# Two attentions with a side chain: the residual sum and the inversion one head later

## The chip, the cores and the metric

The kernel runs on one core of a Trainium2 chip. The metric is the device time of one execution in microseconds; times given as a median are over several executions. The engines are TensorE (PE; its weight loads are PEld), VectorE (DVE), ScalarE (ACT), GpSimd (POOL) and SyncE (SP), each with its own instruction queue that is worked in order; they meet through semaphores.

## The reference, cut to what matters

Eight sequences of 333 tokens (256 image, 77 text) of width 256 go through a token mixer and two layers of attention and experts. The parts around the change are these, for each sequence:

```python
h = h + attn(layernorm(h))                 # 16 heads of 16, softmax over 333 keys (layer 1: causal)
xf = layernorm(h)
# layer 0: softmax gate over 64 experts, top 6, and a shared expert
# layer 1: gate over 8 experts, top 2, and a shared expert
y = shared(xf)                             # (silu(xf @ w1) [* (xf @ w3)]) @ w2
h = h + y + experts(xf, chosen, weights)
```

The attention's softmax takes the maximum of each row of scores away before the exponential. The layernorm in front of the experts takes mean and variance over 256 values of each token, and an inverse square root.

## The kernel before, in words

The program has seven phases one after the other: token mixer, projections of layer 0, attention 0, experts 0, projections of layer 1, attention 1, experts 1. The two attention phases are one function, `attention_beside` (line 712), called with another side class each: `OutputRouteShare0` (line 1061) and `OutputRouteShare1` (line 1373).

**Tiles.** A sequence's 333 tokens are three tiles of 111 (NT = 3). A head's scores are three tiles of 111x333 in PSUM (`a_ps`); attention 1, which is causal, uses 111, 222 and 333 of the columns.

**The attention proper.** It is a software pipeline over sequences and heads, written out by hand in the same order on every engine. In iteration `it` there are 16 heads h. TensorE does for head h, in this order (`batch`, line 917): the shifted scores of sequence it-1 (`shifted_scores`, L876, and in attention 1 the mask L880), two tiles; one step of the group of four heads behind (`times_values` L896 or `turn_outputs` L907); the third tile of the shifted scores; the plain scores of sequence `it` (`scores`, L863), which need the maxima of the head before, since there is one PSUM buffer for them; and then the side work. ScalarE takes the exponentials of the shifted scores (L953). VectorE (`batch`, line 1030) does for head h: every fourth head the division by the row sums (`normalize`, L1024, L1026), the maxima (`maxima`: in attention 1 first the mask L991, then three reductions L997), in heads 7 and 15 the split of the maxima of a half into three bf16 parts (`cut_maxima`, L1006 to L1014), and then the side work. SP stores the parts and loads them back as rows of the stacked queries, which the next iteration reads. Iterations run from 0 to 10. Maxima and plain scores exist in iterations 0 to 7, shifted scores in 1 to 8.

**The side work.** `beside` (line 764) hangs the rest of the layer on the heads: for sequence it-2 the slots k = 0 to 11 on the heads h = k + 4, and for sequence it-3 the slots 12 to 15 on the heads 0 to 3. So sequence 0 has its slots 0 to 11 in iteration 2, and sequence 7 in iteration 9; sequences 0 to 5 have them beside maxima, sequences 6 and 7 have not. Class constants say which step sits in which slot (lines 1067 and 1379). In their order:

- TURN_ATT and OUT (RANK too in attention 0): transposes of the attention's output and the output projection, on TensorE and ScalarE, in slots 0 to 2.
- SUM, on VectorE: the residual sum h += p (L1287, L1616), three `bn_stats` (L1291, L1620), three `bn_aggr` (L1297, L1626).
- INVERT, on POOL: variance plus epsilon and a power (L1157, L1159; L1487, L1489). It waits for the statistics.
- NORM, on VectorE: three normalizations to `a_r_rows` (L1306, L1635). It waits for POOL's result.
- TURN_X, on TensorE: six transposes of these rows (L1197, L1532), then a copy on ScalarE (L1251, L1580). It waits for NORM.
- LOGITS, UP, DOWN and the steps that choose experts follow. In attention 1 the logits (L1538) and the first up-projection (L1506) are in slot 7, two more in slot 8.

POOL also sends the chosen tokens to the experts' buffers by indirect DMAs, `scatter` (L1146 in attention 0, 18 for each sequence, L1476 in attention 1, six). In attention 0 six of them are in slots 13 to 15, and the other twelve run over slots 0 to 11 of the next sequence, behind the step INVERT of the same slot; in attention 1 all six are in slots 13 to 15. POOL's queue is in order, so an inversion stands behind the scatters of the earlier slots.

VectorE's queue is in order too. For head 7 (slot 3) it is: division, maxima, split, SUM. For head 8: maxima, and so on.

Of the kernel before, what the change touches and what calls it, by code (L numbers as in the profile page):

```python
# [1060 lines left out]
class OutputRouteShare0:  # L1061
# [2 lines left out]
    SLICES = 16  # L1064
    VECTOR_STEPS = 29
    POOL_STEPS = 1
    TURN_ATT, RANK, OUT, SUM, INVERT, NORM, TURN_X, LOGITS, UP, DOWN, PLACE, SHARE = 0, 1, 2, 3, 4, 6, 7, 8, 9, 12, 13, 14

    def __init__(self, io):
        self.io = io  # L1070
# [302 lines left out]
class OutputRouteShare1:  # L1373
# [2 lines left out]
    SLICES = 16  # L1376
    VECTOR_STEPS = 22
    POOL_STEPS = 1
    TURN_ATT, OUT, SUM, INVERT, NORM, TURN_X, LOGITS, CHOOSE, GATES, PLACE, DOWN, SHARE = 0, 1, 3, 4, 5, 6, 7, 8, 9, 11, 12, 15
    UP = {7: (0,), 8: (1, 2), 9: (3, 4), 10: (5, 6), 11: (7,)}  # L1380
    MC = HID // 128

# [1090 lines left out]
```

How the kernel before makes its waits and increments, by code:

```python
    def wait(self):  # L87
        self.eng.wait_ge(self.sem, self.base + self.k)
# [96 lines left out]
        @block.sync  # L185
        def _(sp):
            def load_x(n):
                sp.dma_start(xs[n][0:F, :, :], io["x"][n:n + 1].rearrange("a c h l -> (a c) h l")).then_inc(x_loaded[n], 16)
            load_x(0)
            for dst, src in early_loads:
                sp.dma_start(dst, src).then_inc(early, 16)
            load_x(1)
            for dst, src in middle_loads:
                sp.dma_start(dst, src).then_inc(middle, 16)
            for n in range(2, B):
                load_x(n)
            for dst, src in late_loads:
                sp.dma_start(dst, src).then_inc(late, 16)
            sp.wait_ge(ids_set, 5)
            for n in range(B):
                sp.wait_ge(biased, n + 1)
                for c, p0, j, q0, rows in runs:
                    sp.dma_start(t.h[q0:q0 + rows, NT * n + j, :], image[n % 2][p0:p0 + rows, c, :]).then_inc(placed[n % 2], 16)
                sp.dma_start(block_of(t.disp0, n), empty[:, :, :]).then_inc(t.sem.prefilled, 16)
            for u in range(2):
                sp.wait_ge(placed[u], per_image * (B // 2))
            sp.wait_ge(late, 16 * len(late_loads))
            clear_sums(sp, t)
# [3 lines left out]
            def project_inputs(n):  # L215
                pe.wait_ge(x_loaded[n], 16)
                pe.wait_ge(ones_set, n + 1)
                for c in range(IT):
# [14 lines left out]
            def mix(n):  # L234
                pe.wait_ge(ekv_dve, IT * (n + 1))
                for j in range(IT):
```

## Time and profile before

| | us |
|---|---|
| runs of the kernel before, median of 3 | 2111.22 |
| lowest and highest | 2107.78, 2119.34 |
| the profiled execution | 2118.45 |
| its span in the trace | 2116.6 |
| TensorE busy | 1762.2 (83%) |
| VectorE busy | 957.0 (45%) |
| ScalarE busy | 601.7 (28%) |
| GpSimd busy | 579.7 (27%) |

All times of single instructions are from the profiled execution, in us from the start of its span. Attention 0 runs from about 244 to 722, attention 1 from about 1130 to 1694. In a row of the timeline there are the start, the time taken, the engine, the line, the operation, what it writes and reads and how many instructions are merged; the bracket is the idle time of that engine just before, and what ended it. The granted clock is 1.00 for 2.4 GHz and 0.50 for 1.2 GHz.

### The profile page before, as it was taken

Reading aid. Unit: us, or ns where it says so; the run is one execution under the profiler, and the core shown is the slowest. Engines: PE = TensorE matmul, PEld = TensorE weight load, DVE = VectorE, ACT = ScalarE, POOL = GpSimd, SP = SyncE. Lnnn points to the kernel's source line nnn. Section 1 sums busy time; section 2 is a strip of 40 time slices with the busy share of each in tenths; the row PEclk is TensorE's granted clock in tenths of the full one; section 3 lists DMA queues with packets and bytes.
Section 4 is the critical chain, followed back from the end, with each engine's and each line's share of the span. In section 5 each row is a group of like instructions: output and inputs, shape, how many; then the busy total and the mean of one; then the engine's idle time right before and its main releaser. Section 6 shows DMA issues by size and latency. Waiting matters only on the chain. (4 is left out here: it accounts for less than half of the span.)

```text
span 2116.6 us, 37255 instructions
## 1 busy us (share of the span) xinstructions
PE 1762.2 (83%) x10211; PEld 1248.5 (59%) x10212; DVE 957.0 (45%) x2867; ACT 601.7 (28%) x1426; POOL 579.7 (27%) x512
## 2 busy tenths in 40 slices
PE   8938789999997369994784988889889768999997
PEld 6724345555553258882441565656656557888886
DVE  5625567777763213332765766565663301111111
ACT  1113154444453012221330433333334111111111
POOL 2332101445455544442321010111011301222122
PEclk9955579889897679996885688898889889999999
DMA  4347634544410069994683333313210176555554
GB/s 105 135 156 135 122 40 52 65 45 54 43 16 9 9 173 270 272 264 97 114 147 80 38 43 43 60 42 57 38 22 22 30 252 207 173 173 160 163 174 107
DMA packets 207365, 222.75 MB, mean 105 GB/s; under 512 B 58513, under 2 KB 181795, under 8 KB 198718
## 3 DMA queue, kind: packets, MB, share of 16 engines
q1 hardware_dynamic: 157230, 199.35, 38.5%
q0 software_dynamic: 50064, 22.52, 7.5%
q8 instruction: 36, 0.59, 0.1%
q14 instruction: 35, 0.29, 0.0%
HBM read 159.61 MB, written 78.57 MB: 113 GB/s over the span
## 5 line engine op out<-in xcount | busy, mean ns | idle before, releaser
L953 ACT ACTIVATE a_probs<-a_pt 111x333 f32<-111x333 f32 (+2 forms) x768 | 280.8, 402 | 390.6 <-PE a_pt L880 218.3
L997 DVE TENSOR_REDUCE a_nmax<-a_ps 111x1 f32<-111x333 f32 (+2 forms) x768 | 292.8, 439 | 76.6 <-PE a_ps L863 66.9
L863 PE MATMUL a_ps<-kst,qst 96*111 (+3 forms) x768 | 219.7, 364 | 65.3 <-DVE a_nmax L997 41.2
L1146 POOL DMA_INDIRECT disp<-a_r_row_now,a_r_slots x144 | 195.6, 1358 | 207.2 <-issue 158.3
L876 PE MATMUL a_pt<-qst,kst 99*111 (+3 forms) x768 | 225.0, 338 | 24.0 <-ACT a_probs L953 15.2
L876 PEld LDWEIGHTS a_pt<-qst,kst 99*111 (+1 forms) x768 | 109.6, 146 | 170.0 <-issue 98.3
L2191 PE MATMUL e_ph<-e_xT,e_w 128*128 128x128 f32 x1568 | 188.5, 279 | 16.8 <-DMA e_w<-in_ew 16.1
L2191 PEld LDWEIGHTS e_ph<-e_xT,e_w 128*128 128x128 f32 x1568 | 182.1, 194 | 30.3 <-issue 24.9
L863 PEld LDWEIGHTS a_ps<-kst,qst 96*111 (+1 forms) x768 | 108.8, 149 | 136.8 <-DVE a_nmax L997 46.1
L2203 PE MATMUL e_py<-e_w2s,e_g 128*128 x784 | 181.0, 385 | 0.0
L2305 POOL DMA_INDIRECT out<-e_y,e_who x49 | 75.8, 1547 | 340.8 <-DVE e_y L2281 337.6
L2267 DVE COPY e_who<-e_x 128x1 uint32<-128x1 uint32 x49 | 7.5, 154 | 333.4 <-DMA out<-e_y,e_who 311.0
L2203 PEld LDWEIGHTS e_py<-e_w2s,e_g 128*128 128x128 f32 x784 | 146.3, 191 | 20.0
L2248 ACT ACTIVATE e_g<-e_ph 128x512 f32<-128x512 f32 x98 | 58.5, 597 | 305.8 <-PE e_ph L2191 305.8
L896 PE MATMUL a_po<-a_probs,a_values 111*32 111x333 f32 (+2 forms) x1536 | 144.6, 452 | 0.0
L1476 POOL DMA_INDIRECT disp<-a_r_row_now,a_r_slots x48 | 66.5, 1386 | 259.7 <-issue 259.7
L1916 POOL DMA_INDIRECT sum<-e_y,e_who x64 | 98.6, 1540 | 116.0 <-DMA sum<-e_y,e_who 90.4
L1801 PE MATMUL e_ph<-e_xT,e_w 128*88 128x128 f32 x1024 | 125.3, 276 | 0.0
L1801 PEld LDWEIGHTS e_ph<-e_xT,e_w 128*88 128x88 f32 x1024 | 116.4, 159 | 1.4 <-issue 0.3
L991 DVE TENSOR_TENSOR a_ps<-a_ps,a_after 111x333 f32<-111x333 f32 x128 | 65.4, 511 | 96.0 <-PE a_ps L863 92.9
L1506 PE MATMUL a_r_p<-a_r_xT,a_r_sw 128*128 128x333 f32 x256 | 91.2, 500 | 0.0
L1566 PE MATMUL a_r_p<-a_r_sw,a_r_g 128*111 128x256 f32 x384 | 88.7, 382 | 1.2 <-DVE a_r_g L1661 1.2
(291 smaller groups left out, 2501.2 us busy)
## 6 DMA issues: line engine op xcount, KB each, us to landing
e_w<-in_ew SPq DMA_DIRECT2D x49, 1024.0 KB, 5.6
e_w<-in_w SPq DMA_DIRECT2D x64, 352.0 KB
qst<-split SPq DMA_DIRECT2D x192, 83.2 KB
kst<-split SPq DMA_DIRECT2D x192, 83.2 KB
e_w<-in_w SPq DMA_DIRECT2D x64, 176.0 KB
disp<-empty SPq DMA_DIRECT2D x8, 1284.0 KB, 8.6
e_x<-disp SPq DMA_DIRECT2D x64, 160.5 KB, 4.7
e_w2s<-in_ew SPq DMA_DIRECT2D x8, 1024.0 KB, 7.7
```

The source lines that it names most:

```text
L863: nc.tensor.matmul(p_s[:, j, 512 - w:512], qst[0:KROWS, ds(n % ring, 1), h, TP * j:TP * j + TP].rearrange("p a n -> p (a n)"), kst[0:KROWS ...
L876: mm = nc.tensor.matmul(p_t[:, bank, q0:S], kst[:, ds(n % ring, 1), h, TP * i:TP * i + TP].rearrange("p a n -> p (a n)"), qst[:, ds(n % ri ...
L896: mm = nc.tensor.matmul(p_o[VW * a:VW * a + VW, first_key(i):S], values[half][:, i, h % NHALF, :], probs[h % (2 * NGROUP)][:, i, first_key ...
L953: nc.scalar.activation(probs[h % (2 * NGROUP)][:, i, q0:S], p_t[:, (NT * h + i) % n_banks, q0:S], ACT.Exp).then_inc(exp_made, 1)
L997: nc.vector.tensor_reduce(nmax[:, j, h:h + 1], p_s[:, j, 512 - w:512], AX_X, ALU.max, negate=True).then_inc(s_max, 1)
L1146: self.nc.gpsimd.indirect_dma_start(t.disp0, bass.IndirectOffsetOnAxis(ap=self.slots[:, j, k:k + 1], axis=0), self.row_now[:, j, :], None, ...
L1506: mm = self.nc.tensor.matmul(self.p[:, c % 2, 0:S], self.sw1[:, i, 128 * c:128 * c + 128], self.xT[:, i, :], start=(i == 0), stop=(i == 1))
L1566: mm = nc.tensor.matmul(self.p_three[:, j, :], self.g[:, c, TP * j:TP * j + TP], self.sw2[:, c, :], start=(c == 0), stop=(c == MC - 1))
L1801: mm = nc.tensor.matmul(p_h[w][u % 2][:, m, :], w13[u][:, c, I0 * w + IC * m:I0 * w + IC * m + IC], xT[u % 2][:, c, :], start=(c == 0), st ...
L1916: nc.gpsimd.indirect_dma_start(t.sum0[u % 2], bass.IndirectOffsetOnAxis(ap=who[u][:, 0:1], axis=0), y[u][:, :], None, bounds_check=T + PAD ...
L2191: mm = nc.tensor.matmul(p_h[m][:, k, :], w1[u][:, c, h0:h0 + 128], xT[u][:, c, :], start=(c == 0), stop=(c == 1))
L2203: mm = nc.tensor.matmul(p_y[u][:, 0:D], g[u][:, m, :], w2s[:, ds(e, 1), m, :].rearrange("p a n -> p (a n)"), start=(m == 0), stop=(m == MC ...
```

## The change

Two lines of constants. In attention 0, SUM goes from slot 3 to 4 and INVERT from 4 to 5; NORM (6) and TURN_X (7) stay. In attention 1, SUM goes from 3 to 4, INVERT from 4 to 5 and NORM from 5 to 6; TURN_X stays in slot 6. The change is described as "residual sum one head on with statistics and inversion behind it; first half's maxima split three heads on". This is the whole diff:

```diff
@@ class OutputRouteShare0 @@
     SLICES = 16
     VECTOR_STEPS = 29
     POOL_STEPS = 1
-    TURN_ATT, RANK, OUT, SUM, INVERT, NORM, TURN_X, LOGITS, UP, DOWN, PLACE, SHARE = 0, 1, 2, 3, 4, 6, 7, 8, 9, 12, 13, 14
+    TURN_ATT, RANK, OUT, SUM, INVERT, NORM, TURN_X, LOGITS, UP, DOWN, PLACE, SHARE = 0, 1, 2, 4, 5, 6, 7, 8, 9, 12, 13, 14
@@ class OutputRouteShare1 @@
     SLICES = 16
     VECTOR_STEPS = 22
     POOL_STEPS = 1
-    TURN_ATT, OUT, SUM, INVERT, NORM, TURN_X, LOGITS, CHOOSE, GATES, PLACE, DOWN, SHARE = 0, 1, 3, 4, 5, 6, 7, 8, 9, 11, 12, 15
+    TURN_ATT, OUT, SUM, INVERT, NORM, TURN_X, LOGITS, CHOOSE, GATES, PLACE, DOWN, SHARE = 0, 1, 4, 5, 6, 6, 7, 8, 9, 11, 12, 15
```

## Rows read from the trace of the kernel before

**Rows 1.** Stage windows of the attentions: busy us by engine, clock, DMA share, GB/s
```profile
244.00:722.00 478.00, 428.00 (x2312) 233.38 (x2310) 309.61 (x907) 202.55 (x480) 188.69 (x160) 0.84 0.32 39
1130.00:1694.00 564.00, 488.77 (x3015) 330.29 (x3014) 324.77 (x1054) 177.69 (x512) 83.81 (x83) 0.84 0.24 41
```

**Rows 2.** Timeline of VectorE, attention 0, around one SUM
```profile
485.79 0.95 DVE L1287 TENSOR_TENSOR h<-h,a_r_p 111x768 f32 x1 [0.16 <-DVE a_mturned L1014]
...
488.39 2.53 DVE L997 TENSOR_REDUCE a_nmax<-a_ps 111x1 f32<-111x333 f32 x6
492.11 1.33 DVE L997 TENSOR_REDUCE a_nmax<-a_ps 111x1 f32<-111x333 f32 x3 [1.19 <-PE a_ps L863]
```

**Rows 3.** Timeline of TensorE, the same place: scores of heads 9, 10
```profile
489.02 1.15 PE L863 MATMUL a_ps<-kst,qst 96*111 x3 [1.99 <-DVE a_nmax L997]
...
491.59 1.04 PE L863 MATMUL a_ps<-kst,qst 96*111 x3
```

**Rows 4.** Timeline of TensorE, attention 0, scores of head 9 in another batch
```profile
435.38 1.33 PE L863 MATMUL a_ps<-kst,qst 96*111 x3
```

**Rows 5.** Timeline of VectorE, attention 1, around one SUM
```profile
1420.69 0.95 DVE L1616 TENSOR_TENSOR h<-h,a_r_p 111x768 f32 x1 [0.16 <-DVE a_mturned L1014]
...
1423.29 0.49 DVE L991 TENSOR_TENSOR a_ps<-a_ps,a_after 111x333 f32<-111x333 f32 x1
...
1425.50 0.51 DVE L991 TENSOR_TENSOR a_ps<-a_ps,a_after 111x333 f32<-111x333 f32 x1 [0.71 <-PE a_ps L863]
1426.05 0.98 DVE L997 TENSOR_REDUCE a_nmax<-a_ps 111x1 f32<-111x111 f32 x3
1426.94 1.29 DVE L1635 TENSOR_SCALAR a_r_rows<-h,a_r_mv,a_r_rstd 111x256 f32 x3
```

**Rows 6.** Timeline of TensorE, the same place: scores of head 9, transposes
```profile
1424.24 1.22 PE L863 MATMUL a_ps<-kst,qst 96*111 x3 [3.11 <-DVE a_nmax L997]
...
1428.29 1.00 PE L1532 MATMUL a_r_p<-ident,a_r_rows 111*128 111x111 f32 x4 [0.59 <-DVE a_r_rows L1635]
```

**Rows 7.** Windows in attention 0's low-clock stretches, one for each batch
```profile
331.50:337.00 5.50, 5.50 (x29) 4.21 (x21) 4.00 (x11) 2.19 (x7) 0.50 (x1) 0.50 0.93 121
375.50:388.50 13.00, 12.94 (x55) 6.10 (x54) 9.88 (x28) 5.73 (x14) 9.70 (x10) 0.50 0.27 50
430.00:443.00 13.00, 13.00 (x56) 6.45 (x56) 10.17 (x30) 5.28 (x13) 9.26 (x9) 0.50 0.32 38
491.50:494.50 3.00, 3.00 (x13) 2.36 (x13) 2.39 (x7) 1.93 (x5) 2.39 (x3) 0.50 0.40 76
536.00:549.00 13.00, 13.00 (x57) 6.52 (x57) 10.18 (x31) 5.28 (x13) 9.77 (x10) 0.50 0.36 41
597.50:600.00 2.50, 2.50 (x12) 2.00 (x11) 2.14 (x6) 1.68 (x5) 1.89 (x3) 0.50 0.05 1
```

**Rows 8.** Timeline of VectorE, attention 0, SUM of two more batches
```profile
432.16 0.95 DVE L1287 TENSOR_TENSOR h<-h,a_r_p 111x768 f32 x1 [0.17 <-DVE a_mturned L1014]
...
537.84 0.95 DVE L1287 TENSOR_TENSOR h<-h,a_r_p 111x768 f32 x1 [0.16 <-DVE a_mturned L1014]
```

**Rows 9.** Timeline of POOL, attention 0, last scatter before an inversion
```profile
642.67 1.35 POOL L1146 DMA_INDIRECT disp<-a_r_row_now,a_r_slots  x1 [0.30 <-issue]
```

**Rows 10.** Timeline of VectorE, attention 0, NORM of the last two batches
```profile
645.38 1.68 DVE L1306 TENSOR_SCALAR a_r_rows<-h,a_r_mv,a_r_rstd 111x256 f32<-111x256 f32 x3 [5.72 <-POOL a_r_rstd L1159]
...
693.22 1.67 DVE L1306 TENSOR_SCALAR a_r_rows<-h,a_r_mv,a_r_rstd 111x256 f32<-111x256 f32 x3 [5.61 <-POOL a_r_rstd L1159]
```

**Rows 11.** Windows in attention 1's low-clock stretches, two batches
```profile
1423.50:1440.00 16.50, 14.57 (x72) 10.50 (x73) 8.15 (x24) 4.20 (x12) 1.62 (x3) 0.50 0.51 63
1491.50:1505.00 13.50, 12.24 (x64) 9.11 (x64) 6.87 (x19) 3.94 (x11) 0.50 (x1) 0.50 0.67 77
```

**Rows 12.** Timeline of VectorE, attention 1, SUM of the next two batches
```profile
1487.32 0.95 DVE L1616 TENSOR_TENSOR h<-h,a_r_p 111x768 f32 x1 [0.16 <-DVE a_mturned L1014]
...
1553.14 0.95 DVE L1616 TENSOR_TENSOR h<-h,a_r_p 111x768 f32 x1 [0.16 <-DVE a_mturned L1014]
```

## Prediction, made before the changed kernel was run

> **What bounds the kernel now.** I read the stage windows first, then the timeline of each engine around the two edited slots, then the granted clock. The two attentions take 478 and 564 us, and TensorE is busy 428 and 489 of them [rows 1]: a stage of many small waits, with TensorE's order of work as its frame. VectorE can break that frame: it makes the row maxima without which TensorE may not overwrite the scores.
>
> In attention 0, head 7, VectorE does in one run the maxima of head 7, their split, the residual sum with its statistics, and then the maxima of heads 8 and 9, late and back to back (six reductions from 488.39 [rows 2]). From the start of the sum to the next maxima it is 488.39 - 485.79 = 2.60 us. TensorE stands still for 1.99 us for the maxima of head 8 [rows 3], and VectorE in turn waits 1.19 us for the scores of head 10. That is a batch whose clock is still at 2.4 GHz. In a batch that is at 1.2 GHz by then, TensorE is so slow that the scores of head 9 start with no wait in the row [rows 4].
>
> Attention 1 has the same place with a longer stall, 3.11 us, and a second wait right behind it: the transposes of the normalized rows wait for VectorE [rows 5, 6].
>
> **The change, part by part.** The words speak also of a split of the maxima three heads on. The diff has no such line: the split stays at heads 7 and 15, and costs nothing new. Four numbers move: the sum goes from slot 3 to 4 (head 7 to 8), the inversion from 4 to 5 (head 8 to 9), in attention 1 the normalization from 5 to 6 (head 9 to 10). TensorE's TURN_X stays, in slot 7 of attention 0 but in slot 6 of attention 1, where it now shares its head with the normalization. No instruction is added or removed and the moved steps issue no DMA, so SP's queue sees nothing; POOL's queue does, see below. Each attention has eight batches in this stage: six (iterations 2 to 7) with maxima beside them, and two (iterations 8 and 9) without.
>
> *Attention 0, six batches with maxima.* New order on VectorE: maxima 8, sum, maxima 9, maxima 10. From the old start of the sum as zero: maxima 8 end at 1.33, the sum at 1.33 + 2.60 = 3.93, the first reduction of head 9 at 3.93 + 0.44 = 4.37. TensorE starts the scores of head 10 behind that, at about 4.5; before it started them at 491.59 - 485.79 = 5.80 [rows 2, 3]. VectorE's 1.19 us wait goes, its chain is about 1.1 us earlier. What stalls next is TensorE before head 10, some 1 us instead of 1.99 before head 9. This holds in the batches whose clock is high at the sum. The stretches at 1.2 GHz tell which [rows 7]: three begin behind a stall (331.5, 491.5, 597.5), three before the sum (375.5, 430, 536). In the second kind I cost the gain at nothing; TensorE's slow matmuls hide it. So -1.1 x 3 = -3.3 us; if the second kind gains as much, the bound is -6.6, and above it is 0.
>
> The clock: batch 485.79 to 537.84 took 52.05 us with a low stretch of 3.0 us, batch 432.16 to 485.79 took 53.63 with 13.0 [rows 2, 7, 8], or 1.58 / 10.0 = 0.16 us for each us at the low level. The three short stretches (5.5 + 3.0 + 2.5 = 11.0 us) follow the stall; if they vanish with the stall, that is -1.8 us, and if they stay, 0. I take the middle, -0.9.
>
> *Attention 0, the two last batches.* VectorE has no maxima there, so the sum is not later. But POOL is: it works through its scatters, one every 1.35 + 0.30 = 1.65 us [rows 9], and the inversion waits in the queue behind them; VectorE waits 5.72 and 5.61 us for it [rows 10]. One slot later means one scatter more ahead of the inversion, +1.65 us each, with TensorE's transposes waiting at the end of it: +3.3 us. Lower bound 0, if the later slots have slack; the chain here is bare, so I take all. In the six others POOL waits for the statistics and nothing is added.
>
> *Attention 1, six batches with maxima.* Before: sum, maxima 8, wait 0.71, maxima 9, normalize, transposes. From the sum's start the transposes come at 1428.29 - 1420.69 = 7.60 us [rows 5, 6]. Now: maxima 8, sum, maxima 9, wait, maxima 10, normalize. One group of maxima is 1427.03 - 1425.50 = 1.53 us. So 1.53 + 2.60 + 1.53 + 0.71 + 1.53 = 7.90, less the 0.1 by which the rows overlap, plus 1.35 from normalize to transposes = 9.15. TensorE stalls 1.8 us before the scores of head 10 and 2.9 us before the transposes, where it stood 3.11 and 0.59 before: the total grows by about as much. What is behind it (ScalarE's copy, turned outputs, logits, first up-projection) follows in the same order with TensorE busy, so I let the delay through: +1.53 x 6 = +9.2 us. Lower bound 0, if it is absorbed; upper bound in the slower rival. The two last batches have no maxima and keep their times: 0, and POOL has no scatters there.
>
> The clock in attention 1 falls behind that stall in every batch, and stays at 1.2 GHz for 13.5 us or, once, 16.5 [rows 11]. The new pair of stalls is no shorter in sum, so I leave the stretch at its length. The Trainium skill, "TensorE: Matmul & The Clock Gate", "What's actually happening", speaks against my sum: the gate follows how busy the array has recently been, so two broken stalls could hold the clock where one long one lost it. By that reading the sum would be the faster rival's.
>
> *Sum:* -3.3 - 0.9 + 3.3 + 9.2 = +8.3 us. The profiled execution took 2118.45 us (span 2116.6), so it would come to 2126.8; the median of the runs is 7.2 us below that execution, so 2111.2 + 8.3 = **2119.5 us**.
>
> **The rivals.**
> Low stretch gets longer (slower). Place: attention 1, from the transposes to the second up-projection. Stalls of 1.8 and 2.9 us and later heavy work could keep the clock low for one more step, as in the batch from 1420.69: it took 66.63 us with 16.5 us low, the next 65.82 with 13.5 [rows 5, 11, 12]. +0.81 x 6 = +4.9, total +13.2, 2124.4 us. It decides when most of the six low stretches are 16 us or more. For it: one of two rows shows it already. Against: the new fall of the clock is also later.
>
> Clock stays up (faster). By the same rows a low us costs 0.81 / 3.0 = 0.27 us in attention 1, so without the 13.5 us a batch gains 3.6 and loses 1.5: -12.6 in six, with attention 0 at -3.3 - 1.8 + 3.3: -14.4 us, 2096.8 us. The skill's clock-gate section named above is what would carry it. Against: the stall in front of the transposes, 2.9 us, is almost as long as the 3.11 us after which the clock fell; and the attention 0 stall of 1.99 us was enough too.
>
> Absorbed. The later transposes are hidden by slack that the rows do not show (ScalarE is busy for only 4.20 of 16.5 us there [rows 11]), attention 1 is +0, and the total is -0.9: 2110.3 us. Against: TensorE is busy for 14.57 of the same 16.5 us.
>
> The change does not do what it says: true for the split, which isn't in the diff. Were it moved too, its rows would still be read only in the next iteration, and I would keep the forecast's time.
>
> **How the numbers follow.** A measurement of this kernel tells about 0.5% from no change, 10.6 us. Forecast 0.44, of which 0.10 lies past +10.6 us (the 1.53 passes on in full, attention 0 gives nothing); longer stretch 0.26; absorbed 0.17; clock stays up 0.12; the words' split 0.01. Slower: 0.26 + 0.10 = 0.36. Faster: 0.12. Same: 0.52. The range: the sum's own bounds are -6.6 - 1.8 = -8.4 (no cost at all) and +3.3 + 9.2 = +12.5, and the longer stretch adds 4.9, +17.4, with some 3 us of spread of a median: 2102 to 2131. It leaves out the faster rival.
>
> **What would show it.** In the profile after: in attention 0 one head's reductions, not two, between sum and split; the first scores wait there about 1 us; NORM in the last two batches waits on POOL, with the whole batch 1.65 us longer. In attention 1, TensorE waits for the normalized rows near 3 us, six times, where it waited 0.59, and the 3.11 us wait is 1 to 2 us; low stretches of 10 to 14 us; the distance of two sums is 67.3 us where it was 65.8. I'm wrong if that wait is under 1 us, if the clock stays at its high level in attention 1, or if the attention 0 batches shorten by more than 2 us.

## The result, and the profile after

Over 20 runs each, taken in turns, the changed kernel took 2125.34 us (median; 2119.70 to 2139.56) and the kernel before 2118.50 (2104.30 to 2126.50). The ratio is 1.0045, with a 95% interval of 1.0029 to 1.0061: slower by 0.45%, or 2118.50 x 0.0045 = 9.5 us (the two medians by themselves lie 6.8 us apart). The forecast was +8.3 us, between the two. The time that it named, 2119.5 us, stood on the median of three runs of the kernel before, 2111.2; over 20 runs that kernel takes 7.3 us more, and the changed kernel's 2125.34 lies inside the forecast's range of 2102 to 2131.

The first lines of the page after:

```profile
span 2117.9 us, 37250 instructions
...
PE 1755.7 (83%) x10211; PEld 1242.1 (59%) x10212; DVE 957.8 (45%) x2867; ACT 600.2 (28%) x1426; POOL 577.6 (27%) x512
```

The work is the same to a few tenths of a per cent. The span is only 1.3 us longer than before's 2116.6, because this profiled execution (2119.77 us) is one of the fastest of its 20, 5.6 us below their median, while that of before lies on its own median of the 20. So the two spans cannot be set against each other to a few us; the stages can, where they repeat a pattern. From the first maxima to the last residual sum of each attention (starts of the first L997 and the last L1369; of the first L991 and the last L1695):

```
                       before   after
attention 0             476.9   475.1
attention 1             560.8   568.1
all the rest            1078.9  1074.7
```

The rest holds no edited line; its 4.2 us are the spread of single executions (it takes 1070.5 to 1081.5 us over all traces of this case). What is to be explained is +7.3 us in attention 1, and in attention 0 nothing that this one trace shows.

**Attention 1.** The timeline of VectorE around the sum of the batch that answers to [rows 5], with the kernel after:

```profile
1419.69 0.94 DVE L1616 TENSOR_TENSOR h<-h,a_r_p 111x768 f32 x1
...
1424.48 0.51 DVE L991 TENSOR_TENSOR a_ps<-a_ps,a_after 111x333 f32<-111x333 f32 x1 [0.71 <-PE a_ps L863]
1425.02 0.98 DVE L997 TENSOR_REDUCE a_nmax<-a_ps 111x1 f32<-111x111 f32 x3
1425.92 1.05 DVE L1635 TENSOR_SCALAR a_r_rows<-h,a_r_mv,a_r_rstd 111x256 f32 x3
```

and of TensorE there, to be read beside [rows 6]:

```profile
1419.21 1.04 PE L863 MATMUL a_ps<-kst,qst 96*111 x3 [0.40 <-DVE a_nmax L997]
...
1423.22 1.22 PE L863 MATMUL a_ps<-kst,qst 96*111 x3 [1.72 <-DVE a_nmax L997]
...
1427.03 1.37 PE L1532 MATMUL a_r_p<-ident,a_r_rows 111*128 111x111 f32 x6 [2.59 <-DVE a_r_rows L1635]
```

One stall of 3.11 us and one of 0.59 have become three, of 0.40, 1.72 and 2.59: the sum goes from 3.70 to 4.71. VectorE's maxima of head 8, which now stand where the sum stood, start 1.45 us ahead of the sum (at 1418.24), and the transposes come 7.34 us behind its start: 8.79 us, against the 9.15 that was worked out and the 7.60 of before. They do so in every batch. The waits of TensorE over the five batches from 1250 to 1600, in the kernel after (total us, times, longest):

```profile
PE a_r_p L1532 <- DVE a_r_rows L1635: 12.9, 5, 2.6
PE a_ps L863 <- DVE a_nmax L997: 10.2, 10, 1.7
```

and the same view of before:

```profile
PE a_ps L863 <- DVE a_nmax L997: 15.5, 5, 3.1
...
PE a_r_p L1532 <- DVE a_r_rows L1635: 3.0, 5, 0.6
```

23.1 us against 18.5, or 0.92 us a batch. The distance of two sums grew by more: from 1218.8 to 1554.3 are five batches of 67.1 us, where [rows 5, 12] and the three before them give 65.7 (1224.8 to 1553.1). Over these five distances TensorE's busy time and its idle time divide the growth. Here and in all rows of this form below: the window, its length, busy us of PE, PEld, DVE, ACT and POOL, then the granted clock. Before, then after:

```profile
1224.80:1553.14 328.34, 295.63 (x1889) 202.92 (x1885) 199.49 (x645) 110.45 (x321) 52.30 (x50) 0.89 0.30 49
1218.77:1554.32 335.55, 297.12 (x1886) 202.45 (x1885) 198.12 (x647) 110.31 (x320) 52.13 (x50) 0.88 0.29 48
```

TensorE's idle time grew from 32.7 to 38.4 us, 1.14 us a batch, and its busy time by 1.5 us, 0.30 a batch. The busy part is what the clock, which is low for longer, can have added to TensorE's own work. The windows of the six low stretches after:

```profile
1221.00:1238.00 17.00, 12.63 (x56) 9.09 (x57) 7.22 (x23) 3.30 (x9) 1.58 (x3) 0.50 0.53 62
1285.80:1302.80 17.00, 12.39 (x62) 8.53 (x61) 8.13 (x26) 3.93 (x11) 1.60 (x3) 0.50 0.50 63
1354.10:1371.10 17.00, 12.26 (x55) 8.91 (x56) 7.13 (x23) 3.38 (x10) 1.59 (x3) 0.50 0.56 62
1422.30:1439.30 17.00, 12.90 (x56) 9.35 (x57) 7.21 (x22) 3.24 (x9) 1.60 (x3) 0.50 0.52 61
1490.60:1504.20 13.60, 9.89 (x41) 7.75 (x41) 5.76 (x18) 2.33 (x7) 1.48 (x3) 0.50 0.68 77
1555.50:1572.50 17.00, 12.22 (x61) 8.40 (x54) 7.91 (x25) 3.65 (x11) 1.60 (x3) 0.50 0.01 1
```

Five are 17 us long and one 13.6. Before it was the other way round: one of 16.5, the others like the 13.5 of [rows 11]. That is not the change's doing alone: in a second trace of the same code of attention 1 (e1 below) three of the six are 17 us long. Nor does the long stretch show a clear price: the distance behind the short one of after is 66.7 us, those behind the long ones 66.2 to 67.9.

**Attention 0.** The stall behind the sum is shorter, as worked out: where TensorE stood 1.99 us [rows 3], it stands 1.21 in four of the six batches with maxima and 1.36 in the first. Before, only three batches had this wait, since in the three others TensorE was at its low clock by then; so its total is 6.2 us where it was 6.1. TensorE, then VectorE:

```profile
486.64 1.33 PE L863 MATMUL a_ps<-kst,qst 96*111 x3 [1.21 <-DVE a_nmax L997]
```

```profile
483.42 0.94 DVE L1287 TENSOR_TENSOR h<-h,a_r_p 111x768 f32 x1
...
643.71 1.68 DVE L1306 TENSOR_SCALAR a_r_rows<-h,a_r_mv,a_r_rstd 111x256 f32<-111x256 f32 x3 [7.37 <-POOL a_r_rstd L1159]
...
691.94 1.67 DVE L1306 TENSOR_SCALAR a_r_rows<-h,a_r_mv,a_r_rstd 111x256 f32<-111x256 f32 x3 [6.93 <-POOL a_r_rstd L1159]
```

The two waits for POOL that were 5.72 and 5.61 us [rows 10] are 7.37 and 6.93: +1.65 and +1.32. But the low clock behind the stalls is not gone. Before it was 6.8, 3.4 and 3.4 us long there (the windows of [rows 7] lie inside these stretches, so that they read 5.5, 3.0 and 2.5). Windows of attention 0 after:

```profile
432.50:446.00 13.50, 13.12 (x55) 8.21 (x55) 6.46 (x16) 3.83 (x10) 9.92 (x8) 0.50 0.85 79
487.00:493.80 6.80, 6.76 (x30) 4.23 (x31) 4.68 (x12) 2.73 (x7) 5.76 (x6) 0.50 0.72 79
531.40:545.00 13.60, 13.60 (x61) 7.34 (x61) 11.06 (x32) 5.72 (x14) 10.30 (x9) 0.50 0.29 34
```

A whole batch, from sum to sum, shows what that does. After:

```profile
426.99:483.42 56.43, 53.17 (x291) 29.54 (x290) 38.91 (x114) 25.26 (x60) 28.17 (x24) 0.88 0.43 46
```

The batch from 426.99, whose low stretch begins 5.4 us behind its sum, took 56.43 us. No batch of before took over 53.8. Its low stretch is as long as that of the batch from 432.16 (both 13.7 us from end to end), and it is 2.8 us longer. That batch, of before:

```profile
432.16:485.79 53.63, 52.09 (x295) 28.85 (x293) 38.68 (x113) 25.74 (x61) 27.96 (x23) 0.89 0.45 48
485.79:537.84 52.05, 48.31 (x287) 26.93 (x287) 38.34 (x114) 24.84 (x59) 26.63 (x22) 0.95 0.46 49
```

The second row is its neighbour with the short stretch. Against that neighbour, the low stretch ahead of the sum cost 3.8 us of busy time and saved 2.2 us of waiting (idle 1.54 us against 3.74), since TensorE no longer waited for the maxima. The one behind the sum in the kernel after cost 4.9 us of busy time and saved 0.5 (idle 3.26): the wait of 1.21 us had been paid before the clock fell.

### The profile page after: what moved, and what is told of

It reads as the page before. It is cut to its first block and busy times, and to the rows that moved or that the text cites. A ratio compares the mean times of both kernels' runs of the same rounds, so it can differ in the third digit from the quotient of the medians.

```text
span 2117.9 us, 37250 instructions
## 1 busy us (share of the span) xinstructions
PE 1755.7 (83%) x10211; PEld 1242.1 (59%) x10212; DVE 957.8 (45%) x2867; ACT 600.2 (28%) x1426; POOL 577.6 (27%) x512
## 3 DMA queue, kind: packets, MB, share of 16 engines
q1 hardware_dynamic: 157230, 199.35, 38.4%
## 5 line engine op out<-in xcount | busy, mean ns | idle before, releaser
L997 DVE TENSOR_REDUCE a_nmax<-a_ps 111x1 f32<-111x333 f32 (+2 forms) x768 | 292.9, 438 | 72.9 <-PE a_ps L863 62.6
L991 DVE TENSOR_TENSOR a_ps<-a_ps,a_after 111x333 f32<-111x333 f32 x128 | 65.3, 510 | 95.6 <-PE a_ps L863 92.5
```

The costliest lines, as they stand in the source:

```text
L997: nc.vector.tensor_reduce(nmax[:, j, h:h + 1], p_s[:, j, 512 - w:512], AX_X, ALU.max, negate=True).then_inc(s_max, 1)
```

## The experiments

Each ratio is against runs of the kernel before on the same chip, in turns with it, with its 95% interval.

### One attention at a time

```diff
 # e1: attention 0 alone (attention 1 as before)
-    ... OUT, SUM, INVERT, NORM, TURN_X ... = ... 2, 3, 4, 6, 7 ...
+    ... OUT, SUM, INVERT, NORM, TURN_X ... = ... 2, 4, 5, 6, 7 ...
```

> The change in attention 0 alone. My theory (attention 0 gives 3.3 us in the batches at the high clock and loses 3.3 us to POOL's queue in the last two): the time within 3 us of the kernel before, attention 0 from its first reduction to its last residual sum 474 to 478 us where it was 476.9, and NORM of the last two batches waits about 7.3 us for POOL where it waited 5.7. Rival (attention 0 carries a part of the loss): 5 us or more above before, with longer distances between two sums.

```diff
 # e2: attention 1 alone (attention 0 as before)
-    ... OUT, SUM, INVERT, NORM, TURN_X ... = ... 1, 3, 4, 5, 6 ...
+    ... OUT, SUM, INVERT, NORM, TURN_X ... = ... 1, 4, 5, 6, 6 ...
```

> The change in attention 1 alone. My theory (the transposes come 1.5 us later in six batches): 7 to 12 us above before, distance of two sums 67.1 us where it was 65.7, TensorE's wait before the transposes 2.6 us where it was 0.6. Rival (the loss is spread over both attentions, or is the other code's luck): under 4 us above before.

Measured: e1 1.0029 (1.0009 to 1.0049), e2 1.0041 (1.0020 to 1.0062). Attention 1 took 568.6 us in e2's trace and 562.1 in e1's, where its code is that of before. So attention 1 costs what the trace after shows, 7 to 8 us. Attention 0 was 479.9 us in e1 and, unchanged, 478.4 in e2. It costs something, +0.29% or some 6 us by the runs, of which the traces show only a part. The expectation for e1, within 3 us of before, missed; its rival held. The two alone add up to 0.70% where the whole measured 0.45, a gap that the three intervals together allow.

### Attention 1: the sum, or the normalization?

```diff
 # e3: only the normalization moved, in attention 1; all else as before
-    ... OUT, SUM, INVERT, NORM, TURN_X ... = ... 1, 3, 4, 5, 6 ...
+    ... OUT, SUM, INVERT, NORM, TURN_X ... = ... 1, 3, 4, 6, 6 ...
```

> In attention 1 only NORM goes from slot 5 to 6; sum and inversion stay in 3 and 4, and attention 0 is that of before. My theory (what costs is that NORM stands behind the maxima of head 10, in the slot of the transposes): nearly all of the loss is here, 7 to 13 us above before, with TensorE's wait before the transposes 2 us or more and the wait of 3.1 us before the scores of head 9 still there. Rival (the later sum costs, since the whole chain starts a head later): under 3 us above before.

```diff
 # e4: the changed kernel, with attention 1's normalization back in slot 5
-    ... OUT, SUM, INVERT, NORM, TURN_X ... = ... 1, 4, 5, 6, 6 ...
+    ... OUT, SUM, INVERT, NORM, TURN_X ... = ... 1, 4, 5, 5, 6 ...
```

> The changed kernel with attention 1's NORM back in slot 5, straight behind the later sum. My theory: the loss goes; the transposes come about 7.2 us behind the old place of the sum (7.6 before, 9.1 changed), TensorE's wait before the transposes is under 1 us, the longest wait before a score is 1.8 us where it was 3.1, and the kernel is 0 to 5 us below before. If the clock then stays at 2.4 GHz in attention 1, 10 us or more below before. Rival (the later sum costs, wherever NORM is, since POOL's inversion then comes too late for NORM): NORM waits over 0.5 us for POOL in the six batches and the time stays 5 us or more above before.

Measured: e3 1.0066 (1.0041 to 1.0091), e4 1.0012 (0.9996 to 1.0028). The gain of 0 to 5 us expected of e4 did not show in its time, which holds attention 0's loss too. It did in the traces: attention 1 took 572.1 us in e3 and 557.3 in e4, against 560.8 before. The waits of TensorE from 1250 to 1600 in e3:

```profile
PE a_ps L863 <- DVE a_nmax L997: 15.5, 5, 3.1
PE a_r_p L1532 <- DVE a_r_rows L1635: 12.9, 5, 2.6
```

and in e4:

```profile
PE a_ps L863 <- DVE a_nmax L997: 10.3, 10, 1.7
...
PE a_r_p L1532 <- DVE a_r_rows L1635: 3.5, 5, 0.8
```

The two edits act on two different waits and hardly touch each other's. The normalization in the transposes' own slot makes 3.0 us into 12.9, with the sum late or not; the sum one head later makes 15.5 into 10.3. What stands ahead of the normalization in e3 is the maxima of head 10, and nothing else was moved. All of attention 1's loss is the normalization's; the later sum by itself is a gain of 3.5 us in e4's trace, where the change as a whole loses 7.3. With the normalization back, the transposes start 5.43 us behind the sum, as TensorE and VectorE of e4 show:

```profile
1431.03 1.37 PE L1532 MATMUL a_r_p<-ident,a_r_rows 111*128 111x111 f32 x6 [0.68 <-DVE a_r_rows L1635]
```

```profile
1425.60 0.94 DVE L1616 TENSOR_TENSOR h<-h,a_r_p 111x768 f32 x1
...
1429.80 1.18 DVE L1635 TENSOR_SCALAR a_r_rows<-h,a_r_mv,a_r_rstd 111x256 f32 x3
```

In e3 all six low stretches are 17 us long, in e4 two of six. It looks as if the low clock followed the stall in front of the transposes, but e12 below speaks against it: there the transposes wait 2.59 us in every batch, and all six stretches are 13.7 us long. And e3's distances grew by 1.97 us a batch, as much as its waits (18.5 to 28.4 us in five batches), so that its longer stretches show no price of their own, while e1's attention 1, with two more long stretches than before's and the same waits, has distances 0.5 us longer. What sets their length, and what they cost, stays open.

```diff
 # e11: attention 1 as in e4, attention 0 as before
-    ... OUT, SUM, INVERT, NORM, TURN_X ... = ... 1, 3, 4, 5, 6 ...
+    ... OUT, SUM, INVERT, NORM, TURN_X ... = ... 1, 4, 5, 5, 6 ...
```

> Attention 0 as before; in attention 1 the sum in slot 4 and NORM left in 5. My theory: distance of two sums 65.3 us (65.7 before), attention 1 3 to 5 us shorter, and the kernel 2 to 5 us below before. Rival (attention 1's later sum gains nothing once attention 0 is left alone, the two are coupled through the clock): within 1 us of before.

Measured: 0.9972 (0.9943 to 1.0001); attention 1 took 553.9 us. This is the later sum of attention 1 alone: a gain of some 6 us, at the edge of what 12 runs tell from none. Against e4, from which it differs in attention 0 only, it puts 0.4% on that attention's edits, as e1 did with 0.3%.

### Attention 0: POOL's queue, and what is left

```diff
 # e10: attention 0 with the later sum, the inversion in its old slot; attention 1 as before
-    ... OUT, SUM, INVERT, NORM, TURN_X ... = ... 2, 3, 4, 6, 7 ...
+    ... OUT, SUM, INVERT, NORM, TURN_X ... = ... 2, 4, 4, 6, 7 ...
```

> Attention 0 alone, with the sum in slot 4 but the inversion left in slot 4 of POOL's queue. My theory (POOL's queue costs 1.65 us in each of the last two batches): NORM waits for POOL as before, 5.7 us and 5.6 us, not 7.4 and 6.9; the low-clock stretch of the last batch but one is 13.7 us again, not 20.5; the time 2 to 5 us below the run with attention 0's change alone, which was 0.29% above before. Rival (attention 0's loss is in the six batches with maxima, where low-clock stretches now fall on the up-projections): the time stays 4 us or more above before, and batches of 56.5 us are still there.

Measured: 1.0016 (0.9990 to 1.0042). The wait for POOL is back at the length of before (VectorE in e10):

```profile
651.29 1.68 DVE L1306 TENSOR_SCALAR a_r_rows<-h,a_r_mv,a_r_rstd 111x256 f32<-111x256 f32 x3 [5.72 <-POOL a_r_rstd L1159]
```

That part is settled: one slot later is one scatter later, 1.65 us, in the first of the two last batches (distance to the next sum 48.68 us in the kernel after, 47.94 before, 48.01 in e10; less of it passes on than the 1.65). But attention 0 was still 479.4 us long in e10's trace, with one batch of 55.80, so e10's theory and its rival each hold in part. Such a batch is the second part of the loss. In the four traces where the sum sits in its old slot in attention 0 (before, e2, e3, e11), none of the 20 distances between the six batches with maxima is over 53.9 us. In the six where it sits one later and the split is untouched (after, e1, e4, e10 and the two runs below), six of 30 are 55.5 to 56.6 us. In each of the six, a low stretch of 13.7 us begins 3.6 to 6.1 us behind the sum; in the other batches a stretch of that length began ahead of it, by 2 to 5 us. (e10's sixth batch, whose distance runs to one without maxima, is a seventh: its stretch begins 5.8 us behind the sum, and it took 48.64 us where the other five traces have 43.6 to 44.7.) Six batches in six traces, each 4 us above the mean of the 24 others (56.1 against 52.1), are 4 us for each execution. They take back in full what the shorter stall gives: the 30 distances have a mean of 52.9 us, the 20 of the old slot 52.8. The rows above say in part why a stretch behind the sum costs more than one ahead of it: of the 2.8 us between them 1.7 are waiting that only the early one hides. The other 1.1 are busy time; the later stretch lies over the logits and the first up-projections, and that it is this work which suffers is only argued. Why the stretch falls later in one batch and not in the next was not found.

### Both put back

```diff
 # e6, and again e14
-    (attention 0) OUT, SUM, INVERT, NORM, TURN_X = 2, 4, 5, 6, 7
+    (attention 0) OUT, SUM, INVERT, NORM, TURN_X = 2, 4, 4, 6, 7
-    (attention 1) OUT, SUM, INVERT, NORM, TURN_X = 1, 4, 5, 6, 6
+    (attention 1) OUT, SUM, INVERT, NORM, TURN_X = 1, 4, 5, 5, 6
```

(The lines taken away are those of the changed kernel.)

> Both: the sums in slot 4, the inversion of attention 0 left in 4, NORM of attention 1 left in 5. My theory (the parts add): the sum of the two single runs, 0 to 5 us below before. Rival: over 3 us above before.

> Once more the kernel with both steps back (sums in slot 4, inversion of attention 0 in 4, NORM of attention 1 in 5), as the base of the run with the moved split on the same chip, and to narrow its place against before, which was a ratio of 0.998 with both signs in its interval. Theory: 0.997 to 0.999. Rival (no gain): 1.000 or more.

Measured: 0.9982 (0.9954 to 1.0009) and, on another chip, 0.9975 (0.9952 to 0.9997). Attention 0 took 473.5 and 473.0 us, attention 1 554.2 and 553.4, in spans of 2108.5 and 2105.7. The low stretches of attention 1 are all short in both traces; two of e6's:

```profile
1354.80:1368.40 13.60, 11.19 (x49) 7.95 (x49) 7.00 (x22) 2.98 (x8) 1.59 (x3) 0.50 0.63 77
1419.70:1433.20 13.50, 10.77 (x49) 7.95 (x49) 7.13 (x23) 3.00 (x9) 1.59 (x3) 0.50 0.62 78
```

This version is about 0.2% faster than the kernel before, and by its ratio beside that of the changed kernel 0.7% faster than that. The first is small and shows only in the second of the two intervals by itself. Most of it is attention 1's: e11, without any edit in attention 0, is as fast.

### The split that the words speak of

The change is described with a split of the first half's maxima three heads on, which the diff lacks. The forecast gave that no time. It was tried on the changed kernel:

```diff
 # e7: the split of heads 0 to 7 at head 10, ahead of that head's side work
-                        if h % NHALF == NHALF - 1:
-                            cut_maxima(it, h // NHALF)
+                        if h == NHALF + 2:
+                            cut_maxima(it, 0)
+                        if h == NH - 1:
+                            cut_maxima(it, 1)
```

> The changed kernel, and in addition what its words say: the split of the first half's maxima three heads on, from head 7 to head 10, in both attentions. VectorE is 1.3 us lighter before the maxima of head 8 and 1.3 us heavier ahead of NORM. My theory: TensorE's wait before the scores of head 9 goes (0.4 us in attention 1), that before the scores of head 10 shrinks in both attentions by 1 us or more, but in attention 1 the transposes still wait for NORM, which now stands behind the split as well, 2.6 us or more; so the time stays within 3 us of the changed kernel. Rival (the split was what the later sum lacked): 6 us or more below the changed kernel, back at the time of before or under it.

Measured: 1.0190 (1.0142 to 1.0238), far more than anything else here. VectorE of e7 in attention 0:

```profile
563.60 0.74 DVE L1006 CAST a_mparts<-a_nmax 111x24 bf16<-111x24 f32 x1
...
565.02 0.28 DVE L1014 STREAM_TRANSPOSE a_mturned<-a_mparts 128x96 bf16<-128x96 bf16 x1
565.33 1.45 DVE L1308 TENSOR_SCALAR a_r_rows<-h,a_r_mv,a_r_rstd 111x256 f32 x3
```

The split stands right ahead of the normalization and puts it 565.33 - 563.60 = 1.73 us later. The waits of TensorE in e7 from 300 to 640:

```profile
PE a_r_p L1199 <- DVE a_r_rows L1308: 8.4, 6, 2.0
PE a_ps L863 <- DMA kst<-split: 6.2, 1, 6.2
```

Two costs, then. The transposes, which hardly waited in attention 0, wait in every batch, and four of the five distances are 57 us. And in one place of each attention a load of the stacked keys comes late, by 6.2 and 5.3 us (before: 1.9 in attention 0, none in attention 1); in SP's queue such loads stand behind the store of the maxima's parts, which waits for the split. Two edits take them apart. In e9 the same split is made on the kernel before; in e12 it is made on the changed kernel, behind the head's side work instead of ahead of it.

```diff
 # e12: the same, behind the normalization (the place of e7's first call is taken out)
+                        if h == NH - 1:
+                            cut_maxima(it, 1)
...
+                    if first and h == NHALF + 2:
+                        cut_maxima(it, 0)
```

> The kernel before with the split alone moved to head 10, ahead of NORM in attention 0 and behind it in attention 1 (NORM is in head 9 there). By the theory that NORM behind the split costs: attention 1 is not longer than before, attention 0 is some 5 to 25 us longer, with waits before its transposes. By the rival (SP's queue): both attentions longer.

> The split moved to head 10 as in the run before, which cost 1.9%, but placed behind the side work of that head, so that NORM stands ahead of it on VectorE; SP's queue sees the split as late as there. Theory (NORM behind the split was the loss: the transposes waited 1 to 2 us in attention 0 and 3.8 in attention 1, and the low-clock stretch fell on the up-projections): TensorE's wait for the transposes under 0.5 us in attention 0 and 2.6 or less in attention 1, and the time within 10 us of the changed kernel, 2115 to 2135. Rival (SP got the maxima too late and loaded the next stacks too late): still over 2145, with waits for the loads of the stacks.

Measured: e9 1.0080 (1.0051 to 1.0108), e12 1.0085 (1.0054 to 1.0116). e9 bears out the first cost: in attention 0, where the split stands ahead of the normalization, it takes 497.5 us against 476.9 before, and in attention 1, where it stands behind, 560.6 against 560.8. e12 shows it again, at 2135.2 us just outside its expected 2115 to 2135. Behind the normalization the split costs 0.4% over the changed kernel instead of 1.45%: attention 0 falls from 501.1 us in e7 to 487.4 in e12, and attention 1, where the transposes' wait falls from 3.75 to 2.59 us, from 581.1 to 568.3. The late keys stay, with waits of 6.4 and 4.0 us in e12. One more run puts e12's split on the version of e6.

```diff
 # e13: e6, with the split as in e12
```

> Sums in slot 4, inversion of attention 0 in 4, NORM of attention 1 in 5, and the first half's split in head 10 behind the side work. VectorE is 1.3 us lighter up to NORM in both attentions: NORM and the transposes come 1 us earlier, the waits of 1.2 and 1.7 us before the scores shrink. Theory: 3 to 10 us below the same kernel without the moved split, 2100 to 2110. Rival (the 1.3 us fall on the maxima of head 11 instead, nothing is gained): within 3 us of it.

Measured: 1.0027 (0.9998 to 1.0056), beside e14's 0.9975 on the same chip. A gain had been expected of it, and that theory fell: the split off the sum's head does not pay even where nothing stands behind it. The waits of TensorE in attention 0 of e13, 240 to 720:

```profile
PE a_ps L863 <- DMA kst<-split: 11.2, 4, 6.5
```

With 3.8 us more in attention 1, 15.0 us in five places of e13, where the kernel before has one of 1.9. Attention 0 is 13 us longer than in e14, attention 1 7 us. Attention 1's loss lies wholly ahead of its first sum, where the 3.8 us wait is too (101.0 us from the first maxima to that sum, 94.3 in e14; 425.7 and 425.5 from the first sum to the last). Of attention 0's, 8.5 us lie there, with a wait of 6.5 us (1.0 in e14). That the DMA waits stand for all of it is not shown; three of the five distances in attention 0 are also 54 to 57 us long.

## Why the prediction was right, and where it was not

**Attention 1, +9.2 forecast, +7.3 in the trace after, +7.8 over before in e2.** The mechanism is the one forecast. The wait for the normalized rows is 2.59 us, six times, for "near 3"; the scores' wait is 1.72, for 1.8; distances of sums are 67.1, for 67.3. The term was a little over-sized: three normalizations took 1.05 us where they had taken 1.29 [rows 5], and each group of maxima overlaps what follows by some 0.1 us, which the forecast took off once only. So the transposes came 8.79 - 7.60 = 1.19 us later and not 1.53, or 7.1 us in six batches. The scores of head 9 wait 0.40 us as well, which the forecast did not have.

**The low stretch that keeps its length: wrong.** It was forecast at 10 to 14 us in most batches. Five of six were 17, the sign by which the slower rival was to be known. Its price was not paid: a batch grew by 1.44 us in all, 1.14 of it idle time and 0.30 busy time, where the rival had 1.53 + 0.81. The rival's 0.81 us was read off two neighbouring batches; in e3, where all six stretches are long, no such amount is left beside the waits.

**The clock that stays up: no.** The reading of the Trainium skill, "TensorE: Matmul & The Clock Gate", "What's actually happening", that the gate follows how busy the array has been, had been held against the sum. The clock fell all the same in six of six batches. It fell 0.8 to 2.9 us behind the start of the sum, so each time before the transposes' stall, which begins 4.6 us behind it or later, and in two batches before the stall of the scores as well. Ahead of one of these two falls, at 1285.8, the window of the kernel after is

```profile
1279.00:1285.80 6.80, 6.12 (x48) 3.33 (x46) 5.30 (x16) 2.87 (x9) 0.00 (x0) 1.00 0.02 3
```

TensorE was busy for 6.12 of 6.80 us, with the 0.38 us wait in it, and still lost its clock. So these falls can't be put down to the two longer stalls, and by the profile's busy time the trace neither bears the page's rule out nor refutes it. The forecast's own argument against this rival, that a stall of 2.9 us would be long enough to lose the clock, is not what happened.

**Absorbed: no.** e3 against e4 shows the transposes' delay reach the time.

**Attention 0, -3.3 and -0.9: given back.** The stall shrank from 1.99 to 1.21 us, for "about 1". The wrong step was to take the batches in two fixed kinds, three that meet the stall at the high clock and gain and three that do not. With the sum one head later five of six met it, and the total of the wait stayed (6.1 and 6.2 us). The gain was over-sized too: batches whose low stretch behind the sum is 3.4 us long took 52.0 to 52.6 us with the old slot and 51.3 to 52.4 with the new (the first batch aside), some 0.5 us less and not 1.1. Nor did the clock gain: behind the shorter stall it was low for 6.8 us in four batches, where before had 6.8, 3.4 and 3.4, and in one for 13.7, at a place that costs some 4 us. The low time in attention 0 stayed the same (145.8 us after, 148.1 before). The price of 0.16 us for each low us was misread as well. The distance from 485.79 to 537.84 holds the head of the next low stretch, which begins at 535.6, so that it has 5.6 low us and not 3.0, and that from 432.16 has 11.3 and not 13.0; 1.58 us over 5.7 is 0.28.

Over the traces that share the edit (after, e1, e4) attention 0 took 475.1, 479.9 and 480.1 us; with the old code (before, e2, e3, e11) 476.9, 478.4, 474.3 and 477.0: a mean of +1.7 us, in a spread of 4 to 5. The forecast had -0.9 for attention 0 in all; the runs of e1 say +0.29%, between 0.09 and 0.49. Between those two the size is left open.

**POOL, +1.65 each.** Measured +1.65 and +1.32 at the wait, of which 0.74 us is seen in the distance of the two sums; e10 takes both away. The whole batch was to be 1.65 us longer and was not.

**The split, no cost: wrong, and it did not count.** Its rows are indeed read only in the next iteration, but at head 10 it is also what VectorE does ahead of the normalization, and what SP's queue waits for. +1.9% measured, where the forecast would have kept its time. It was not in the diff.

The total, +8.3 forecast and +9.5 measured, is thus two mechanisms right (attention 1, a little over-sized, and POOL, of which less passes on) and one gain that was not there. That it came out within 1.2 us is in part luck: attention 1 was forecast 1.4 to 1.9 us too high and attention 0 too low.

## What to carry to other kernels

In a software pipeline, a step on one engine and the step on another that reads its result should not share a slot: the producer then stands behind its own engine's work of that slot, and the consumer waits for all of it (3.0 us of waits became 12.9 in five batches, and 0.3 to 0.7% of the kernel). When a long step is moved to shorten a stall, leave its followers where they are if their inputs still come in time: the sums alone moved gave some 0.2%, the sums with their followers cost 0.45%. Ask of every moved step also what stands behind it in the queues that carry no arithmetic, and do not book a gain in clock for a shorter stall. It can come and be worth nothing: in e13 attention 0's first batch ran at 2.4 GHz throughout, in e12, with the same stall of 0.8 us, the same batch was at 1.2 GHz for 3.4 us, and both took 49.7 us.

## What was not expected of the hardware

**The place of a low stretch counts more than its length.** In attention 0, 13.7 us at 1.2 GHz that begin 2 to 5 us ahead of the sum go with batches of 52.7 to 53.9 us, and the same length that begins 4 to 6 us behind it with 55.5 to 56.6. TensorE reads as busy in both (13.00 of 13.00 us [rows 7], 13.12 of 13.50 after). What differs is also what the batch can hide: with the early stretch TensorE no longer waits for the maxima, with the late one it has paid that wait at the high clock already.

**A busy TensorE does not keep its clock.** In the window from 430 to 443 of before it was busy throughout and had half the clock throughout [rows 7]. Nor had it stood before the clock fell there, as the window ahead of the fall shows, where it still had its full clock (before, 5.50 us long):

```profile
424.00:429.50 5.50, 5.34 (x31) 2.80 (x29) 2.01 (x6) 3.14 (x8) 4.52 (x4) 1.00 0.07 2
```

Ahead of the fall behind the 1.99 us stall the window holds the stall, and TensorE was busy for less:

```profile
485.70:491.20 5.50, 3.39 (x24) 1.20 (x23) 4.79 (x13) 1.99 (x5) 3.52 (x4) 1.00 0.08 4
```

The busier engine got the longer low stretch, 13.7 us against 3.4. A busy share in the profile counts matmuls of few rows, such as L1191's, as busy; that they are the reason was not tried.

**VectorE's normalization has no fixed price.** The same three instructions over 111x256 took 1.05, 1.18 or 1.29 us in most batches of attention 1, by the kernel, and 1.05 to 1.83 in attention 0. What they run beside differs; which neighbour it is was not tried.
